# A four-layer graph network: one tile of thirteen moved from the counting layer's one-hot products to a gather with a float32 product

### What is the reference?

```python
def _L1_gnn_ref(x, edge_index, W_l, b_l, W_r):
    src, dst = edge_index[0], edge_index[1]
    agg = segment_sum(x[src], dst, num_segments=n)
    cnt = segment_sum(ones(E), dst, num_segments=n)
    mean = agg / maximum(cnt, 1.0)[:, None]
    return mean @ W_l.T + b_l + x @ W_r.T
...
x = layernorm(x + L0(x, edge_index, edge_weight, ...))
x = layernorm(x + L1(x, edge_index, W_l, b_l, W_r))
x = layernorm(x + L2(x, src, dst, edge_type_8, ...))
x = layernorm(x + L3(x, edge_attr_16, ..., src, dst, edge_type_90))
```

### Which lines change?

The last tile of each batch leaves the counting. `make_onehots`, the gangs and the codes cover 12 tiles, in two gangs of six, one for each PSUM buffer. GpSimd copies the tile's slot one-hot (8 columns) to float32 and gathers its 128 source rows from `rows1`; the slot products take a float32 product (8 slots x 17 columns) in among the 25. The column of ones moves from place 48 to place 16, so that it follows the first part of x. The eight slots of the last tile in `tall` are cleared once.

```diff
@@ -36,7 +36,9 @@
 ROUND = float(3 << 22)
 GD = GROUPS * D
 
-DUOS = (T + 1) // 2
+
+COUNTED = T - 1
+DUOS = COUNTED // 2
 
 
 W = 8
@@ -69,7 +71,9 @@
 FAR_COLS = [PARTS * D, PARTS * D + 1, PARTS * D, PARTS * 2 * D]
 FAR_STRIDE = [256, 256, 256, 512]
 FAR_BANKS = [3, 3, 3, 5]
-GANGS = [(0, 5), (5, 9), (9, 13)]
+GANGS = [(0, 6), (6, COUNTED)]
+
+PART_AT, COUNT_AT = [0, D + 1, 2 * D + 1], D
 
 
 class Steps:
@@ -147,6 +151,9 @@
         band_room.at = 0
         product = band_room.cut(2 * TYPED * D * D, fp32)
         n = max(4 * T * W * TYPES, 4 * TYPED * P)
+        band_room.at = 0
+        onehot_last = band_room.cut(4 * W, fp32).rearrange("p (q w) -> p q w", q=2)
+        row_last = band_room.cut(2 * BATCHES, i32)
         slots_wide_room = Room(sb("wide_room", [P, n], bf16), n)
         typed_onehot = slots_wide_room.cut(2 * T * TYPES * W).rearrange("p (q t c) -> p q t c", q=2, t=T)
         slots_typed = slots_wide_room.cut(2 * T * TYPES * W, fp32)
...
@@ -585,6 +593,18 @@
                                 rows[:, q, t, 0:width], None, table_of(layer),
                                 bass.IndirectOffsetOnAxis(row_ring[:, q, t:t + 1], 0)).then_inc(gathered[layer][q], 16)
 
+            def gather_last():
+
+                last_of = lambda t: t.rearrange("p (b t) -> p b t", t=T)[:, :, T - 1]
+                nc.gpsimd.tensor_copy(row_last, last_of(rows0[:])).then_inc(row_last_ready, 1)
+                pool.wait_ge(row_last_ready, 1)
+                for b in range(BATCHES):
+                    pool.wait_ge(scattered[1], b + 1)
+                    nc.gpsimd.tensor_copy(onehot_last[:, b % 2], onehot8[:, :, b * T + T - 1]).then_inc(onehot_last_ready, 1)
+                    nc.gpsimd.indirect_dma_start(
+                        rows[:, b % 2, T - 1, 0:D], None, table_of(1),
+                        bass.IndirectOffsetOnAxis(row_last[:, b:b + 1], 0)).then_inc(gathered[1][b % 2], 16)
+
             def far_gather(layer):
 
                 width = ROW3 if layer == 3 else D
@@ -607,6 +627,8 @@
                 with pool.If_eq(is_far, 0):
                     if layer in PICKING:
                         gather(layer)
+                    else:
+                        gather_last()
                 with pool.Else():
                     far_gather(layer)
 
@@ -717,10 +739,10 @@
                 def take_gang(b, q, k):
 
                     lo, hi = GANGS[k]
-                    act.wait_ge(gang_filled, b * 3 + (k + 7))
+                    act.wait_ge(gang_filled, b * 2 + (k + 5))
                     act.wait_ge(scattered[1], b + 1)
                     nc.scalar.copy(tall[:, q, 0:HI * SLOTS].rearrange("p (h t w) -> p t h w", h=HI, w=W)[:, lo:hi],
-                                   gang_sums((q + k) % 2, hi - lo).rearrange("p t (h w) -> p t h w", w=W)).then_inc(gang_out, 1)
+                                   gang_sums(k, hi - lo).rearrange("p t (h w) -> p t h w", w=W)).then_inc(gang_out, 1)
 
                 def take_slots(b, q):
 
@@ -733,7 +755,6 @@
                     if before:
                         take_slots(b - 1, 1 - q)
                     take_gang(b, q, 1)
-                    take_gang(b, q, 2)
 
                 body(0, 0, False)
                 body(1, 1, True)
@@ -916,11 +937,10 @@
 
             whole_of(src_hi, P)
             def by_batch(t):
-                return t.rearrange("p (b t) -> p b t", t=T)
-
-            V.memset(codes1[:, :, :, T:2 * DUOS], 0.0)
-            V.scalar_tensor_tensor(codes1[:, :, 0, 0:T], by_batch(src_hi), -float(P), by_batch(rows0[:]), ALU.mult, ALU.add)
-            link(V.scalar_tensor_tensor(codes1[:, :, 1, 0:T], by_batch(src_hi), float(W), by_batch(offset), ALU.mult, ALU.add))
+                return t.rearrange("p (b t) -> p b t", t=T)[:, :, 0:COUNTED]
+
+            V.scalar_tensor_tensor(codes1[:, :, 0, :], by_batch(src_hi), -float(P), by_batch(rows0[:]), ALU.mult, ALU.add)
+            link(V.scalar_tensor_tensor(codes1[:, :, 1, :], by_batch(src_hi), float(W), by_batch(offset), ALU.mult, ALU.add))
 
             dve.wait_ge(loaded["types"], 64)
             V.tensor_copy(type8[:], edge_i["type8"])
@@ -989,9 +1009,10 @@
                 near_link(V.tensor_copy(by_bank(agg[:]), back[:, :, :, 0:D]))
                 if layer < 2:
                     for k in range(1, PARTS):
-                        near_link(V.tensor_tensor(by_bank(agg[:]), by_bank(agg[:]), back[:, :, :, k * D:(k + 1) * D], ALU.add))
+                        at = PART_AT[k] if layer == 1 else k * D
+                        near_link(V.tensor_tensor(by_bank(agg[:]), by_bank(agg[:]), back[:, :, :, at:at + D], ALU.add))
                 if layer == 1:
-                    near_link(V.tensor_copy(inv_count[:].rearrange("p (b h) -> p b h", b=5), back[:, :, :, c - 1]))
+                    near_link(V.tensor_copy(inv_count[:].rearrange("p (b h) -> p b h", b=5), back[:, :, :, COUNT_AT]))
                 if layer == 3:
                     near_link(V.tensor_copy(by_bank(agg2[:]), back[:, :, :, D:2 * D]))
                 dve.sem_inc(sums_taken, 1)
@@ -1139,9 +1160,11 @@
 
             def counting():
 
-                part = [xparts1[:, :, k * D:(k + 1) * D] for k in range(PARTS)]
-                V.memset(xparts1[:, :, PARTS * D:PARTS * D + 1], 1.0)
+                part = [xparts1[:, :, at:at + D] for at in PART_AT]
+                V.memset(xparts1[:, :, COUNT_AT:COUNT_AT + 1], 1.0)
+                V.memset(rows[:, :, T - 1, COUNT_AT:COUNT_AT + 1], 1.0)
                 V.memset(tall[:, :, HI * SLOTS:HI * SLOTS + P - SLOTS], 0.0)
+                V.memset(tall[:, :, 0:HI * SLOTS].rearrange("p q (h s) -> p q h s", h=HI)[:, :, :, COUNTED * W:SLOTS], 0.0)
                 near_link(V.tensor_copy(part[0], x))
                 near_link(V.tensor_tensor(square[:], x, part[0], ALU.subtract))
                 near_link(V.tensor_copy(part[1], square[:]))
@@ -1152,7 +1175,7 @@
                 def body(b, q, turn, before):
 
                     if before:
-                        dve.wait_ge(gang_filled, b * 3 + 3)
+                        dve.wait_ge(gang_filled, b * 2 + 2)
                         make_onehots(b, q)
                     if before >= 1:
                         make_window(1, b - 1, 1 - q)
...
@@ -1552,45 +1577,49 @@
 
                 pe.sem_inc(scattered[1], 2)
                 pe.sem_inc(window_ready[1], 2)
-                pe.sem_inc(gang_filled, 6)
+                pe.sem_inc(gang_filled, 4)
 
                 def count_gang(b, q, k):
 
                     lo, hi = GANGS[k]
                     if k == 0:
                         pe.wait_ge(gang_ready, b + 1)
-                    pe.wait_ge(gang_out, b * 3 + (k + 1))
+                    pe.wait_ge(gang_out, b * 2 + (k + 1))
                     for t in range(lo, hi):
-                        last = nc.tensor.matmul(gang_sums((q + k) % 2, hi - lo)[:, t - lo, :], edge_onehot[:, q, t // 2, 0:P, t % 2],
+                        last = nc.tensor.matmul(gang_sums(k, hi - lo)[:, t - lo, :], edge_onehot[:, q, t // 2, 0:P, t % 2],
                                                 edge_onehot[:, q, t // 2, P:P + PAIR, t % 2], start=True, stop=True)
                     last.then_inc(gang_filled, 1)
 
-                def sum_slots(b, q):
-
-                    pe.wait_ge(gang_out, b * 3 + 5)
+                def sum_slots(b, q, turn):
+
+                    pe.wait_ge(gathered[1][q], turn * 16 + 16)
+                    pe.wait_ge(onehot_last_ready, b + 1)
+                    pe.wait_ge(gang_out, b * 2 + 4)
                     pe.wait_ge(slots_out[1], b + 1)
                     for h in range(HI):
                         last = nc.tensor.matmul(psum[:, SLOT_BANK[1], 0:OUT_COLS[1]], tall[:, q, h * SLOTS:h * SLOTS + P], xparts1[:, h, :],
                                                 start=h == 0, stop=h == HI - 1)
+                        if h == 0:
+                            nc.tensor.matmul(psum[COUNTED * W:SLOTS, SLOT_BANK[1], 0:D + 1], onehot_last[:, q, :],
+                                             rows[:, q, T - 1, 0:D + 1], start=False, stop=False, skip_group_check=True)
                     last.then_inc(scattered[1], 1)
 
                 pe.wait_ge(attr_scored, 2)
 
-                def body(b, q, before):
+                def body(b, q, turn, before):
                     count_gang(b, q, 0)
                     if before:
-                        sum_slots(b - 1, 1 - q)
+                        sum_slots(b - 1, 1 - q, turn - 1 + q)
                     count_gang(b, q, 1)
-                    count_gang(b, q, 2)
                     if before:
                         add_slots(1, b - 1, 1 - q)
 
-                body(0, 0, False)
-                body(1, 1, True)
+                body(0, 0, 0, False)
+                body(1, 1, 0, True)
                 with pe.Fori(0, TURNS - 1) as i:
                     for q in range(2):
-                        body(i * 2 + (2 + q), q, True)
```

(20 more changed lines are left out.)

### What does the profiler show before the change?

One profiled execution on the slowest core, in us unless ns is written; L12 is line 12 of the kernel. 1 busy time (PEld: TensorE's weight loads), 2 busy tenths in 40 slices (PEclk: granted clock), 3 DMA queues, 4 the chain that ended last, 5 costly groups with the idle time before them and its releaser, 6 DMA issues.

```text
span 1652.5 us, 76759 instructions
## 1 busy us (share of the span) xinstructions
PE 1492.0 (90%) x32002; PEld 1320.4 (80%) x32002; DVE 1294.4 (78%) x2307; ACT 472.4 (29%) x1305; POOL 906.7 (55%) x910
## 2 busy tenths in 40 slices
PE   3899999999888887999999999857899999999995
PEld 3889989998755656899989999723788888888884
DVE  8689989998799996465655566455799999999997
ACT  0122222222388883133333333333111111111111
POOL 1466666776000000677777777400777777777772
PEclk9999999999699997899999999855999999999997
DMA  5889989998100005777777777349556556565651
GB/s 145 308 302 321 314 286 320 320 324 280 37 0 0 0 0 67 197 234 218 232 211 221 227 228 224 104 177 365 175 175 197 182 183 198 175 204 175 202 179 42
DMA packets 206505, 320.23 MB, mean 194 GB/s; under 512 B 44801, under 2 KB 186369, under 8 KB 198273
## 3 DMA queue, kind: packets, MB, share of 16 engines
q1 hardware_dynamic: 176086, 311.87, 56.5%
q0 software_dynamic: 28768, 7.61, 4.8%
q10 hardware_dynamic: 1610, 0.18, 0.1%
HBM read 207.46 MB, written 112.12 MB: 193 GB/s over the span
## 4 chain that ended last, share of the span: by engine, by line
PE 45%; DMA 19%; DVE 16%; issue 11%; POOL 5%; ACT 2%; SPq 1%; DVEq 1%; POOLq 0%; ACTq 0%
PE psum L1441 30%; DMA rows<-rows,row_ring 10%; DVE room L968 7%; POOL rows L584 5%; DMA wide_room<-edge_codes 4%; PE psum L1454 4%; PE psum L1409 2%; DMA rows<-attr 2%; PE psum L1474 1%; PE psum L1682 1%; PE psum L1469 1%; DMA room<-edge_codes 1%; DVE msg L1111 1%; DMA rows<-in_x,row_ring 1%; PE psum L1486 1%
## 5 line engine op out<-in xcount | busy, mean ns | idle before, releaser
L584 POOL DMA_INDIRECT rows<-rows,row_ring x651 | 653.2, 1003 | 557.1 <-issue 532.3
L1441 PE MATMUL psum<-xparts,room 128*128 128x80 bf16 x22785 | 870.4, 203 | 18.9 <-DVE masked L1044 5.6
L1441 PEld LDWEIGHTS psum<-xparts,room 128*128 128x128 bf16 x22785 | 839.9, 101 | 46.5 <-issue 41.2
L584 POOL DMA_INDIRECT rows<-in_x,row_ring x248 | 245.6, 990 | 163.2 <-issue 92.8
L1044 DVE TENSOR_TENSOR masked<-psum,in_group 128x720 f32<-128x720 f32 (+2 forms) x186 | 155.4, 835 | 127.6 <-PE psum L1441 117.7
L968 DVE TENSOR_TENSOR room<-catT,src_codes 128x1792 bf16<-128x1792 f16 x124 | 161.9, 1345 | 8.8 <-issue 8.0
L722 ACT CAST room<-psum 128x1000 bf16<-128x1000 f32 x186 | 157.8, 888 | 36.3 <-PE psum L1564 36.1
L1023 DVE TENSOR_SCALAR room<-room,block_code 128x1152 bf16<-128x1152 f16 x310 | 160.4, 521 | 7.1 <-DMA room<-edge_codes 6.2
L1454 PE MATMUL psum<-wrel_parts,wide_room 90*128 90x256 bf16 x1302 | 152.9, 273 | 0.0
L1454 PEld LDWEIGHTS psum<-wrel_parts,wide_room 90*128 90x128 bf16 x1302 | 122.3, 98 | 25.2 <-issue 11.7
L1564 PE MATMUL psum<-room 128*128 128x200 bf16 x806 | 105.5, 257 | 37.4 <-ACT room L722 25.9
(11 more groups left out here) (190 smaller groups left out, 1328.8 us busy)
## 6 DMA issues: line engine op xcount, KB each, us to landing
pick_one_hots<-room SPq DMA_DIRECT2D x62, 1440.0 KB
room<-pick_one_hots SPq DMA_DIRECT2D x62, 1120.0 KB
room<-pick_one_hots SPq DMA_DIRECT2D x62, 800.0 KB
room<-pick_one_hots SPq DMA_DIRECT2D x31, 640.0 KB
rows<-attr SPq DMA_DIRECT2D x25, 765.0 KB, 8.2
room<-edge_codes SPq DMA_DIRECT2D x62, 288.0 KB
room<-pick_one_hots SPq DMA_DIRECT2D x31, 480.0 KB
wide_room<-edge_codes SPq DMA_DIRECT2D x62, 224.0 KB
```

The costliest lines, as they stand in the source:

```text
L584: nc.gpsimd.indirect_dma_start(rows[:, q, t, 0:width], None, table_of(layer), bass.IndirectOffsetOnAxis(row_ring[:, q, t:t + 1], 0)).then_ ...
L1441: last = nc.tensor.matmul(picked_rows(layer, q)[:, t, :], one_hots[:, q, j, t * P:(t + 1) * P], xparts[:, j, k, :], start=j == 0 and k == ...
```

### How long did it take before?

| what | value |
|---|---|
| median of 3 runs | 1649.54 us (1648.11 to 1651.2) |
| profiled execution: its own time, its span | 1654.37 us, 1652.5 us |
| busy over the span: PE, DVE, ACT, POOL | 90%, 78%, 29%, 55% |
| counting layer, first to last gang product | 441.2 to 635.0 us (193.8 us, 62 batches) |
| busy in 441 to 640 us: PE, DVE, ACT, POOL | 160.3, 183.2, 159.1, 0.0 us of 199 |
| granted clock of TensorE in 441 to 640 us | 0.97 |
| idle before the gang products in that stretch | 37.4 us, 25.9 until ACT's evacuation, 8.7 until the one-hots |
| an indirect gather of 128 rows on POOL, other layers | 1,003 ns (x651) |
| layer 0's result to the DRAM table `rows1` | issued at 437.0 us, 3.8 us to landing |
| first slot product | 446.2 us |

### What was predicted before the run?

The TensorE and ScalarE ring was to bound the counting layer: 0.09 + 1.21 + 0.24 + 0.20 + 1.20 = 2.94 us a batch. That gains 0.18 us x 61 = 11 us; forecast 1638.5 us, range 1625.5 to 1650.

### Did it help?

Change in run time: +1.6%.

The changed kernel takes 1677.09 us, median of 4 runs (1670.94 to 1682.22), against 1650.06 us for the kernel before on the same chip: a ratio of 1.0158, 95% interval 1.0138 to 1.0178. It is 27 us slower where 11 us faster was forecast.

The account below looks back on a forecast made before the run.

Parts of the forecast that it names:

- each gather may start two batches ahead and should land in time: Counting layer: GpSimd's gathers of the last tile's rows were to start up to two batches early and arrive in time.
- priced GpSimd at 1.0 us a batch: Counting layer: the gathers were to cost about 1.0 us of GpSimd a batch, an engine that had been idle there.
- VectorE's gain: Counting layer: one of seven tile pairs leaves both one-hot products, 384 ns a batch, so VectorE alone could reach about 2.74 us.
- the ring that I named: Counting layer: TensorE and ScalarE's cycle from slot products through gang products to evacuation, 2.94 us, above VectorE's 2.74, setting the pace.
- the float32 product: In the ring: estimated at 0.2 us, half of the 0.42 us of the 128-column float32 product.
- an evacuation of 1,200 columns: In the ring: about 1.20 us, by the step from 800 to 1,000 columns.
- the new clears: Ahead of the counting loop: clears added by the change were to lose 0.5 us.
- The slower case that I named: In the ring: float32 product and its waits cost 0.5 us, ring takes 3.24 us, time near 1657 us; slower 0.13.

### Why was the prediction wrong?

- **Main cause.** The forecast said that each gather may start two batches ahead and should land in time. That step failed. Between the end of the slot products that free a gather's buffer and the slot products that need its rows lie two batches of 2.91 us less the 1.05 us of the slot products themselves, about 4.8 us. In the trace of the changed kernel a late gather needs 1.09 us for the cast ahead of it, 0.16 us between, 3.26 us for its issue and 1.28 us to land: 5.79 us. This happens 15 times in 62 batches, and the slot products wait 24.3 us in all. With the gathers given four buffers and the work otherwise unchanged, the wait is gone and the kernel takes 1645.3 us, 0.9946 of the kernel before; with the cast moved behind the gather, out of its way, it takes 1647.4 us, 0.9964. The changed kernel stood at 1.0158. TensorE's loop holds four batches a turn in both of these; with two a turn as in the changed kernel, but no gathers at all, the batch was just as short (2.92 us).

- **Why the gather was late.** I priced GpSimd at 1.0 us a batch, from the gathers of the other layers. The price holds only when VectorE lets it through: 33 of 62 issues took 0.97 us, 14 took 1.5 and 15 took 3.2. The longest start 0.1 us ahead of VectorE's pair of one-hot products, and all the stretched ones end 0.84 to 0.90 us after one of these products does. With the codes that the one-hots compare made float32, the products last 1.8 to 1.9 times as long, and the longest issue goes from 3.26 to 9.9 us and ends 0.84 us after a product again. The page "SBUF — State Buffer" of the Trainium skill, section "Who interferes with whom", says that a VectorE instruction with two SBUF inputs contends with a GpSimd instruction that reads SBUF, because its second input comes through the shared read interface. The traces agree: the one-hot product has two SBUF inputs, and the gather, which takes its indices from SBUF, was held up at either rate (3.26 and 9.9 us, 0.97 us free). VectorE's addition out of PSUM, which has one SBUF input, did not hold an issue up: in the changed kernel the issue of 508.65 ran beside the one of 508.67 and took 0.97 us.

- **What the waits cost beyond themselves.** The batch was 3.45 us in place of the 2.91 us that it takes without them: 0.54 x 62 = 33.5 us, of which the waits are 24.3. The rest lies behind them, where TensorE's granted clock was lower. TensorE stood idle for 1.59 us until 461.17, and then worked a part of the next two batches at the lower of its two levels (1.2 GHz in place of 2.4): six gang products took 1.18 us at 462.15, in place of 0.70 us, and the two batches took 6.63 us at a granted clock of 0.74 on the mean. Behind two of the waits, which ended at 586.97 and 641.33, the clock stayed at 1.00, and the next two batches took 5.69 us. From one start of the slot products to the next, the 15 batches that hold a wait took 4.35 us on the mean, 1.47 more than the 2.88 with four buffers: 22 us. The pairs of batches behind the 12 waits after which the clock fell and two more batches came took 80.5 us in all, where 12 x 5.69 is 68.3: 12 us more. The two make up the loss. Over 470 to 640 us the granted clock was 0.88, where the three kernels without the waits (four buffers, no gathers, the cast behind the gather) show 1.00 over 470 to 620.

- **VectorE's gain was there.** The forecast took off one of seven pairs, 384 ns a batch; 331 ns came.

- **The batch without the waits.** The forecast was 2.94 us, from a ring of slot products (0.20 us of it for the float32 product), second gang and evacuation. The float32 product takes 0.21 us, an evacuation of 1,200 columns 1.16 us for the 1.20 forecast, and the batch was 2.91 to 2.92 us in all three kernels without the waits. The sizes were right, but no run shows the ring that I named to set the batch, so the near total is luck in part. With four buffers the chain of waits puts 33.7% on the gang products, 25.9% on VectorE's products and 0.8% on ScalarE's evacuation: as that chain reads it, TensorE's own work and its exchange with VectorE set the pace.

- **A slip in the sum.** The forecast of 1638.5 us is 1649.5 less 11; the 0.5 us that it names as lost to the new clears is not in it, and 1639.0 would follow. No run shows the 0.5 us: with four buffers, clears included, the gang products begin at 441.1 us, and at 441.2 in the kernel before.

- **The slower case that I named was another one.** I gave slower 0.13, for a float32 product at 0.5 us; that product was as cheap as thought, and lateness was not priced at all.

- **Still open.** Gathers in time shorten the counting layer by 13.4 us (180.4 in place of 193.8), but the kernel by only about 9. In the profiled executions, layer 2's first gather to the end took 985.8 us before and 987.3 to 990.3 in the changed kernel and the three without the waits, though the code of those layers is the same; the runs of the kernel before spread over 6 us on that chip, and no run was made for this.

### What carries over to other kernels?

An engine that is idle for a whole stage is not free of charge there: before GpSimd is given work, look at what VectorE runs meanwhile, and price a gather at its own 0.97 us plus the longest run of VectorE products with two SBUF inputs, such as the one-hots here, that it can meet. What comes from such an engine into a tight loop needs a lead for the worst case, not for the mean. Here two batches of lead failed one time in four, and either more buffers or one small cast taken out of the way was enough.

### What did the runs show of the hardware that I had not expected?

- A gather's issue can miss a short gap. With float32 codes, the issue of 477.23 waited through two pairs of one-hot products, although from 481.64 to 481.96 only a window comparison (0.27 us) and an addition out of PSUM (0.27 us) ran between them. Another got through such a gap: that of 470.02 took 3.20 us and ended 0.84 us after the product ahead of the gap.
- Which of the two starts first, by the profile, does not decide alone. In the changed kernel the issue of 540.76 started 0.11 us ahead of the products and was held up through both (3.26 us); with float32 codes that of 592.17 started 0.22 us ahead and took 0.97 us, and that of 596.93, 0.10 us ahead, took 0.97 us too.
- The hold-up went one way as far as these runs show: GpSimd's instructions were stretched, VectorE's products were not (1,397 and 951 ns with GpSimd idle; 1,396 and 950 ns with four buffers, where GpSimd was busy, time held up included, for 139.2 of 150 us).
- Where the issue falls in VectorE's turn decides its length: with the cast moved behind it, the longest was 1.74 us, at the same lead and beside the same products.
